# Attention and a mixing layer: layer-norm inputs and statistics of the next batch made by ScalarE instead of VectorE, with three orders of work changed beside them

**Profiler page.** The page is one execution under the profiler, slowest core; times in us unless marked ns, Lnnn a source line. Parts: engine busy times, 40 slices in busy tenths (PEclk is TensorE's granted clock), DMA queues, the critical chain, the costliest instruction groups (busy, mean ns, idle before and its releaser), DMA issues. The chain is left out here.

```text
span 2848.1 us, 35993 instructions
## 1 busy us (share of the span) xinstructions
PE 2670.5 (94%) x11376; PEld 1800.3 (63%) x11376; DVE 1782.4 (63%) x2761; ACT 1258.6 (44%) x1719; POOL 1425.2 (50%) x738
## 2 busy tenths in 40 slices
PE   5998999999899999989999998999679999999999
PEld 4655655565565566656556565665357777777777
DVE  5556456546645654564565456455388787878785
ACT  2444244334434433443443344344355565556554
POOL 2575466557545655754565565466523333333333
PEclk9999999999999999999999999999889999999999
DMA  3211021121112112111211211112212121212110
GB/s 104 59 38 36 23 72 34 30 64 40 34 25 75 31 30 65 42 34 27 75 31 30 65 42 34 27 45 68 85 53 74 58 75 57 75 57 75 55 64 30
DMA packets 89739, 145.06 MB, mean 51 GB/s; under 512 B 20096, under 2 KB 20608, under 8 KB 89600
## 3 DMA queue, kind: packets, MB, share of 16 engines
q1 hardware_dynamic: 89600, 143.19, 17.6%
HBM read 75.24 MB, written 33.81 MB: 38 GB/s over the span
## 5 line engine op out<-in xcount | busy, mean ns | idle before, releaser
L305 POOL TENSOR_TENSOR acc<-acc,probs 128x1024 f32<-128x1024 f32 x384 | 915.1, 2383 | 215.8 <-ACT probs L578 187.1
L394 DVE TENSOR_REDUCE half_max<-ps_max 128x1 f32<-128x512 f32 x1024 | 678.7, 686 | 517.1 <-PE ps_max L700 511.3
L578 ACT ACTIVATE probs<-ps_st 128x1024 f32<-128x1024 f32 x512 | 522.2, 1024 | 702.4 <-PE ps_st L721 677.0
L732 PE MATMUL ps_o<-probs,v 128*64 128x512 f32 x2048 | 474.2, 605 | 12.9 <-issue 12.9
L301 POOL TENSOR_TENSOR acc<-probs 128x1024 f32<-128x1024 f32 x64 | 157.4, 2460 | 626.4 <-ACT probs L578 626.4
L700 PE MATMUL ps_max<-kA,qA 128*128 128x512 f32 x1024 | 394.6, 425 | 66.3 <-DVE half_max L394 51.1
L720 PE MATMUL ps_st<-qA,kA 128*128 128x512 f32 x1024 | 419.7, 410 | 7.7 <-DMA qB<-max_row 2.4
L721 PE MATMUL ps_st<-qB,kB 65*128 65x512 f32 x1024 | 412.7, 403 | 0.0
L700 PEld LDWEIGHTS ps_max<-kA,qA 128*128 128x128 f32 x1024 | 192.4, 192 | 207.2 <-DVE half_max L394 95.9
L732 PEld LDWEIGHTS ps_o<-probs,v 128*64 128x64 f32 x2048 | 137.4, 138 | 284.5 <-issue 256.2
L720 PEld LDWEIGHTS ps_st<-qA,kA 128*128 128x128 f32 x1024 | 197.4, 193 | 76.0 <-ACT probs L578 33.5
(11 more groups left out here) (166 smaller groups left out, 4539.4 us busy)
## 6 DMA issues: line engine op xcount, KB each, us to landing
stage<-in_L_attn_x_dram SPq DMA_DIRECT2D x32, 512.0 KB, 5.7
qA<-qA SPq DMA_DIRECT2D x128, 128.0 KB, 2.2
kB<-kA SPq DMA_DIRECT2D x128, 128.0 KB, 2.3
o_scratch<-oT SPq DMA_DIRECT2D x128, 128.0 KB, 2.3
stage<-o_scratch SPq DMA_DIRECT2D x16, 1024.0 KB, 5.6
xc<-in_L_attn_x_dram SPq DMA_DIRECT2D x16, 1024.0 KB, 5.4
out_dram<-gate SPq DMA_DIRECT2D x64, 256.0 KB, 2.0
inv_cols<-inv_scratch SPq DMA_DIRECT2D x126, 128.0 KB, 2.8
```

The source lines that it names most:

```text
L305: pool.tensor_tensor(acc[:, :], acc[:, :], probs[:, j, :], ALU.add).then_inc(acc_done, 1)
L394: dve.tensor_reduce(half_max[:, r, kh:kh + 1], ps_max[(j + 1) % 2][:, :], AX_X, ALU.max).then_inc(max_done, 1)
L578: act.activation(probs[:, j, :], ps_st[j % 2][:, :], ACT.Exp).then_inc(exp_done, 1)
L732: ins = pe.matmul(ps_o[half * DH:(half + 1) * DH, :], v[:, j, hd * DH:(hd + 1) * DH], probs[:, j, half * HALF:(half + 1) * HALF], start=(j ...
```

**Old kernel.**

| | before |
|---|---|
| median of 3 runs | 2854.5 us (2852.35 to 2860.09) |
| profiled execution: its time, its span | 2849.87 us, 2848.1 us |
| TensorE matmuls (PE) busy | 2670.5 us (94%) |
| VectorE (DVE) busy | 1782.4 us (63%) |
| GpSimd (POOL) busy | 1425.2 us (50%) |
| ScalarE (ACT) busy | 1258.6 us (44%) |
| granted TensorE clock, mean over the span | 0.977 |

**Reference program.**

```python
x = L0_attn_x                                     # (8, 1024, 512) f32
x = x + attn(layernorm(x)); x = x + ffn(layernorm(x))

def layernorm(x): return (x - mean(x)) / sqrt(var(x) + 1e-5)       # over the last axis

def attn(x):                                      # 8 heads of 64
    qk = (x @ W_qk + b_qk).reshape(b, s, 8, 64, 2); q, k = qk[..., 0], qk[..., 1]
    v = (x @ W_v + b_v).reshape(b, s, 8, 64)
    p = softmax(einsum('bihd,bjhd->bhij', q, k) * 64 ** -0.5)
    o = einsum('bhij,bjhd->bihd', p, v).reshape(b, s, 512)
    return (norm(o @ W_out + b_out) * gamma + beta + x) * 2 ** -0.5

def ffn(x):
    xr, xk = (m * x + (1 - m) * shifted(x) for m in (mu_r, mu_k))  # shifted: one row later
    return sigmoid(xr @ W_r.T) * (square(relu(xk @ W_k.T)) @ W_v.T)
```

**Modification.**

- ScalarE makes all tiles of `xhat` of the next batch, as `Identity` with scale `rstd` and bias `shift`, between exponentials of the heads at places 5 and 6, and copies mean and `rstd` to `ln1_stats`. VectorE no longer does either, but for the first batch.
- GpSimd makes `shift` = -mean x rstd, two more operations per batch.
- In the head at place 7 ScalarE copies the sums (`store_sums`) ahead of the turned tiles 6 and 7, no longer behind them.
- In the same head TensorE issues the matmuls of `rows` 1 and 2 in the middle and ahead of the projection of q and k, no longer behind it; VectorE reduces two more maxima ahead of the low parts.

```diff
@@ -95,6 +95,8 @@
         rstd = sb("rstd", [P, TT])
         neg_half = sb("neg_half", [P, TT])
         eps = sb("eps", [P, TT])
+        neg_one = sb("neg_one", [P, TT])
+        shift = sb("shift", [P, TT])
 
         raw_area = probs[:, :, :].rearrange("p a b -> p (a b)")
         wqk_raw = raw_area[:, 0:KC * 2 * C].rearrange("p (k h d s) -> p k h d s", k=KC, h=HEADS, s=2)
@@ -131,6 +133,8 @@
         bn_step = sem("bn_step")
         eps_done = sem("eps_done")
         rstd_done = sem("rstd_done")
+        rstd_step = sem("rstd_step")
+        shift_step = sem("shift_step")
         half_set = sem("half_set")
         xhat_done = sem("xhat_done")
         xhatT_done = sem("xhatT_done")
@@ -284,13 +288,18 @@
                                    pattern=[[-1, P]], channel_multiplier=1).then_inc(ident_set, 1)
                 pool.memset(neg_half[:, :], -0.5).then_inc(half_set, 1)
                 pool.memset(eps[:, :], EPS).then_inc(half_set, 1)
-                pool.wait_ge(half_set, 2)
+                pool.memset(neg_one[:, :], -1.0).then_inc(half_set, 1)
+                pool.wait_ge(half_set, 3)
 
                 def rstd_of(b):
                     pool.wait_ge(bn_done, b + 1)
                     pool.tensor_tensor(rstd[:, :], mean_var[:, :, 1], eps[:, :], ALU.add).then_inc(eps_done, 1)
                     pool.wait_ge(eps_done, b + 1)
-                    pool.tensor_tensor(rstd[:, :], rstd[:, :], neg_half[:, :], ALU.pow).then_inc(rstd_done, 1)
+                    pool.tensor_tensor(shift[:, :], mean_var[:, :, 0], neg_one[:, :], ALU.mult).then_inc(shift_step, 1)
+                    pool.tensor_tensor(rstd[:, :], rstd[:, :], neg_half[:, :], ALU.pow).then_inc(rstd_step, 1)
+                    pool.wait_ge(shift_step, b + 1)
+                    pool.wait_ge(rstd_step, b + 1)
+                    pool.tensor_tensor(shift[:, :], shift[:, :], rstd[:, :], ALU.mult).then_inc(rstd_done, 1)
 
                 def add_probs(b, h, j):
 
@@ -440,12 +449,7 @@
                     reduce_max(b, h + 1, 3, 4)
                     if h >= 1:
                         invert_sums(b, h - 1)
-                    reduce_max(b, h + 1, 4, 10)
-                    if extra and place == 5:
-                        keep_stats(b + 1)
-                        for t in range(4):
-                            normalise(b + 1, t)
-                    reduce_max(b, h + 1, 10, 16)
+                    reduce_max(b, h + 1, 4, 16)
                     join_max(b, h + 1)
 
                 def late_v_head(b, h):
@@ -474,8 +478,6 @@
                     store_qk_lo(b, h + 1, 1)
                     for t in range(2, 4):
                         store_xT_lo(b + 1, t, turn_bank(t))
-                    normalise(b + 1, 4)
-                    normalise(b + 1, 5)
                     reduce_max(b, h + 1, 0, 2)
                     store_xT_lo(b + 1, 4, turn_bank(4))
                     reduce_max(b, h + 1, 2, 4)
@@ -483,8 +485,6 @@
                     reduce_max(b, h + 1, 4, 5)
                     store_xT_lo(b + 1, 5, turn_bank(5))
                     reduce_max(b, h + 1, 5, 7)
-                    normalise(b + 1, 6)
-                    normalise(b + 1, 7)
                     reduce_max(b, h + 1, 7, 16)
                     join_max(b, h + 1)
 
@@ -492,10 +492,10 @@
                     store_qk_lo(b, h + 1, 0)
                     for t in range(6, 8):
                         store_xT_lo(b + 1, t, turn_bank(t))
-                    reduce_max(b, h + 1, 0, 1)
+                    reduce_max(b, h + 1, 0, 3)
                     invert_sums(b, h - 1)
                     store_qk_lo(b, h + 1, 1)
-                    reduce_max(b, h + 1, 1, 7)
+                    reduce_max(b, h + 1, 3, 7)
                     store_v(b + 1, 0)
                     reduce_max(b, h + 1, 7, 9)
                     store_v(b + 1, 1)
@@ -543,6 +543,18 @@
                     act.wait_ge(wq_scaled, kc + 1)
                     act.activation(wqk_hi[:, kc, :, 0, :], wqk_raw[:, kc, :, :, 0], ACT.Copy).then_inc(wq_hi_done, 1)
 
+                def keep_stats(b):
+
+                    act.wait_ge(rstd_done, b + 1)
+                    act.activation(ln1_stats[:, bass.ds(b * TT, TT), 0], mean_var[:, :, 0], ACT.Copy)
+                    act.activation(ln1_stats[:, bass.ds(b * TT, TT), 1], rstd[:, :], ACT.Copy).then_inc(stats_kept, 1)
+
+                def normalise(b, t):
+                    if t >= XHATS:
+                        act.wait_ge(xhatT_done, 8 * b + t - XHATS + 1)
+                    act.activation(xhat[t % XHATS][:, :], xb[:, t, :], ACT.Identity, scale=rstd[:, t:t + 1],
+                                   bias=shift[:, t:t + 1]).then_inc(xhat_done, 1)
+
                 def store_xT_hi(b, t, turned):
                     act.wait_ge(xhatT_done, 8 * b + t + 1)
                     act.activation(xT_hi[:, :, t * P:(t + 1) * P], turned, ACT.Copy).then_inc(xT_hi_done, 1)
@@ -559,12 +571,15 @@
                     act.wait_ge(max_turned, 8 * b + h + 1)
                     act.activation(max_row[:, :], ps_max[0][0:TT, 0:P], ACT.Copy).then_inc(max_row_done, 1)
 
-                def store_o(b, h):
+                def store_sums(b, h):
 
                     act.wait_ge(sum_done, 8 * b + h + 1)
                     if h >= 1:
                         act.wait_ge(o_done, 8 * b + h)
                     act.activation(sums[:, :], ps_max[1][:, :], ACT.Copy).then_inc(sum_copied, 1)
+
+                def store_o(b, h):
+
                     act.wait_ge(pv_done, 8 * b + h + 1)
                     act.wait_ge(oT_free[h % 2], 128 * b + 16 + 32 * (h // 2))
                     act.activation(oT[h % 2][:, :], ps_o[:, :], ACT.Copy).then_inc(o_copied, 1)
@@ -596,30 +611,56 @@
                         store_qk_hi(b, h + 1, 0)
                     store_max_row(b, h)
                     if h >= 1:
+                        store_sums(b, h - 1)
                         store_o(b, h - 1)
                     if more:
                         store_qk_hi(b, h + 1, 1)
                     exponent(b, h, 0, TT)
 
+                def scaling_head(b, h):
+                    store_qk_hi(b, h + 1, 0)
+                    store_max_row(b, h)
+                    store_sums(b, h - 1)
+                    store_o(b, h - 1)
+                    store_qk_hi(b, h + 1, 1)
+                    exponent(b, h, 0, 4)
+                    keep_stats(b + 1)
+                    normalise(b + 1, 0)
+                    exponent(b, h, 4, 5)
+                    normalise(b + 1, 1)
+                    exponent(b, h, 5, 6)
+                    normalise(b + 1, 2)
+                    exponent(b, h, 6, 7)
+                    normalise(b + 1, 3)
+                    exponent(b, h, 7, 8)
+
                 def turning_head(b, h):
                     store_qk_hi(b, h + 1, 0)
                     store_max_row(b, h)
+                    store_sums(b, h - 1)
                     store_o(b, h - 1)
-                    for t in range(2):
-                        store_xT_hi(b + 1, t, turn_bank(t))
+                    store_xT_hi(b + 1, 0, turn_bank(0))
+                    normalise(b + 1, 4)
+                    store_xT_hi(b + 1, 1, turn_bank(1))
                     store_qk_hi(b, h + 1, 1)
                     store_xT_hi(b + 1, 2, turn_bank(2))
                     exponent(b, h, 0, 1)
                     store_xT_hi(b + 1, 3, turn_bank(3))
                     exponent(b, h, 1, 2)
+                    normalise(b + 1, 5)
                     store_xT_hi(b + 1, 4, turn_bank(4))
                     exponent(b, h, 2, 4)
                     store_xT_hi(b + 1, 5, turn_bank(5))
-                    exponent(b, h, 4, TT)
+                    exponent(b, h, 4, 5)
+                    normalise(b + 1, 6)
+                    exponent(b, h, 5, 6)
+                    normalise(b + 1, 7)
+                    exponent(b, h, 6, TT)
 
                 def early_v_head(b, h):
                     store_qk_hi(b, h + 1, 0)
                     store_max_row(b, h)
+                    store_sums(b, h - 1)
                     store_xT_hi(b + 1, 6, turn_bank(6))
                     store_xT_hi(b + 1, 7, turn_bank(7))
                     store_o(b, h - 1)
@@ -629,7 +670,9 @@
 
                 def head(b, h, last):
                     place = h % HEADS
-                    if place == 6 and not last:
+                    if place == 5 and not last:
+                        scaling_head(b, h)
+                    elif place == 6 and not last:
                         turning_head(b, h)
                     elif place == 7 and not last:
                         early_v_head(b, h)
@@ -897,11 +940,14 @@
                     rows(b, h + 1, 0, 1)
                     scores(b, h, 0, 1)
                     free_of_xhat(b + 1, 7)
-                    project_qk(b, h + 1, 1, 0, 12)
+                    rows(b, h + 1, 1, 2)
+                    project_qk(b, h + 1, 1, 0, 6)
```

(6 more changed lines are left out.)

**Effect.** Run time went down by 2.9%.

| | before | after |
|---|---|---|
| median of four runs | 2853.43 us (2852.05 to 2860.09) | 2771.2 us (2770.28 to 2776.32) |
| profiled execution: its time, its span | 2849.87 us, 2848.1 us | 2776.32 us, 2774.5 us |
| TensorE busy | 2670.5 us | 2641.1 us |
| VectorE busy | 1782.4 us | 1685.7 us |
| ScalarE busy | 1258.6 us | 1295.2 us |

The ratio is 0.9711, 95% interval 0.9691 to 0.9731: the change saves 82.2 us. The two profiled executions lie 73.6 us apart in span.

What follows compares the result with a forecast made beforehand. TensorE bounds the attention pass; less waiting for maxima (51.1 us) and copied sums (most of 8.9 us) plus 16 us of clock, at most 76 us, less about 11 us given back, gives 65 us: 2790 us, range 2774 to 2816 us.

Steps and rivals of the forecast that it cites:

- the main mechanism: Place-5 head: VectorE's four normalisations (8.13 us) between two row maxima make TensorE wait 5.36 us; the change removes them.
- the waiting time: TensorE's waits for maxima (37.5 us by seven turns, 13.6 us other) and most of 8.9 us for copied sums go.
- the 11 us: Delayed copies of turned tiles and GpSimd's sums finishing just in time give back about 11 us of the gain.
- ScalarE has room: About 0.60 us per 128x512 pass, 5 us more per batch, fits gaps where ScalarE waits for scores, off the path.
- the price of the slow clock: After the stall TensorE's matmuls take 0.63 us instead of 0.39 us; removing this saves 2.3 us per turn, 16 us.
- The counter-case: ScalarE waits for the deviation, exponentials queue behind; over 11 us per batch eats the gain, about 2870 us; chance slower 0.03.

**Why the prediction was wrong.**

The prediction was 2790 us, with 2774 to 2816 us as its range; 2771.2 us came, 2.8 us below the range. The direction and the main mechanism were right, and the gain was forecast as 65 us where it is 82.2 us. Heads are named by their place, 0 to 7, among the eight heads of a batch.

**The main cause of the gain** is that VectorE no longer holds four normalisations (8.13 us, and 9.8 us with two copies of statistics ahead of them) between two row maxima, in the middle of the head at place 5. With the normalisations and the statistics moved to ScalarE, and the orders at place 7 as before, the time fell from 2857.2 to 2786.6 us (ratio 0.9753, against 0.9711 for the whole change), and the seven place-5 heads went from 239.9 to 182.7 us. That it is the moment and not the engine was shown by leaving the work on VectorE, but in the gap behind the last maximum: 2779.5 us, ratio 0.9727. With two of the four tiles left between the maxima TensorE's wait there was 2.45 us instead of 5.36 us, and the time 2821.1 us (ratio 0.9869). How much of the cause is the place between the maxima, and how much that GpSimd's sums ran beside it and made it long, the runs do not part. The second cause is the orders in the head at place 7: alone they gave 2834.2 us (ratio 0.9915), with those heads at 280.1 us instead of 296.6 us.

**Right in size, partly by luck: the waiting time.** The prediction had TensorE wait 60 us less (51.1 us for maxima and 8.9 us for copied sums), with about 11 us given back by delayed copies and sums, so 49 us. By the windows of the heads at places 5, 6 and 7 TensorE's idle time fell by 48.2 us. But the 11 us did not come as forecast: TensorE waited for the copies of turned tiles 3.2 us and for GpSimd's sums 7.0 us after the change, as against 3.2 and 6.9 us before. In their place stand a DMA wait that was hidden before (2.4 us, now 9.4 us), 1.7 us of waiting for VectorE's low part of k, and 4.4 us of the 51.1 us of waiting for maxima, which lie in the first 65 us of the run and are the same after. That these come to about as much is luck.

**Right: ScalarE has room.** The estimate for one tile was 0.60 us, from a copy out of PSUM; the operation took 0.81 us from SBUF, a third more. It cost nothing that shows, as ScalarE waits for scores around it, and TensorE's waits for exponentials stayed at 1.6 us. The Trainium skill ("ScalarE: Activation LUTs", "What ACT_TABLE_LOAD costs") gives 186 ns, 93 ns for each scale or bias read from memory, and 0.833 ns per element in a row; with both, an estimate from that page is 0.80 us for 512 elements, and the trace agrees with 0.81 us.

**The step that failed: the price of the slow clock.** The prediction put it at 7 x 2.3 = 16 us; the traces show 26.2 us, for two reasons.

First, 2.3 us came from the ratio of two record durations, 0.39 and 0.63 us. Matmuls are pipelined, so that records overlap; the rate is in the distance of their starts. Timeline of TensorE before, inside the slow stretch:

```profile
991.18 0.63 PE L700 MATMUL ps_max<-kA,qA 128*128 128x512 f32 x1
991.61 0.63 PE L720 MATMUL ps_st<-qA,kA 128*128 128x512 f32 x1
992.04 0.63 PE L721 MATMUL ps_st<-qB,kB 65*128 65x512 f32 x1
```

Starts are 0.43 us apart, and 0.23 us at full clock (994.93 and 995.16 us). So 6.0 us cost 6.0 x (1 - 0.23/0.43) = 2.8 us per head, 19.5 us in seven; the windows show 19.6 us. Windows before, around the stall:

```profile
978.00:983.50 5.50, 5.50 (x24) 2.11 (x22) 5.50 (x5) 1.11 (x2) 5.34 (x3) 1.00 0.01 3
983.50:988.89 5.39, 0.03 (x2) 0.01 (x1) 5.39 (x5) 1.02 (x1) 3.92 (x2) 0.92 0.00 0
988.89:994.40 5.51, 5.51 (x13) 4.35 (x14) 2.34 (x4) 0.77 (x1) 0.00 (x0) 0.50 0.00 0
994.90:998.90 4.00, 4.00 (x19) 1.39 (x19) 2.36 (x4) 1.36 (x2) 3.52 (x2) 1.00 0.24 53
```

At a granted clock of 0.50, the 1.2 GHz level, 13 matmuls fit in 5.51 us, right behind 5.36 us in which TensorE stood still; then the clock is 1.00, the 2.4 GHz level, again. The Trainium skill ("TensorE: Matmul & The Clock Gate", "What's actually happening") has the clock halved by default and released by activity; the trace agrees, with 0.50 behind the stall.

Second, the sum counted the slow clock at place 5 alone. At place 7, waits of 1.27 and 1.30 us brought it too: four of the seven heads took some 43 us against 41.5 us, and with the orders at place 7 alone changed all seven ran at full clock. That is 6.6 us of busy time in the seven heads. So 16 us should have been 26.2 us; with 48.2 us of waiting and 1.7 us of busy time at place 6 that are not the clock's, the three heads make 76.1 us.

**What else stood against the range.** The sum was made on one profiled execution, at 2849.87 us, and taken off a median of 2854.5 us. The two profiled executions differ by 73.6 us in span, but the medians by 82.2 us: the one before was 3.6 us faster than its median, the one after the slowest of its four, 5.1 us above. The lower edge of the range left 80.5 us of gain. With 26.2 us for the clock the same sum would give about 2779 us, inside the range; what is left to 2771.2 us is the size of this spread between executions, whose cause no run shows.

**The counter-case did not come.** It was that ScalarE waits for the deviation, which now takes one more product on GpSimd, and that exponentials queue up behind it. GpSimd's additional product was done at 931.95 us in a head in which ScalarE asked for it at 940.0 us, and ahead of none of its 56 operations for the tiles did ScalarE stand idle.

**To carry to other kernels.**

A wait of the bounding engine costs more than its length when the engine's clock falls behind it: price a stall of TensorE as idle time plus the slow matmuls that follow, from the distance of starts and not from record durations, and look for slow windows at short stalls too. Before work goes to another engine, look for a gap in the queue that it stands in: four operations of 8.13 us between two maxima, beside another engine's sums, took 1.90 us a few microseconds behind them, and nearly the whole gain came without a second engine. An engine with long waits for the bounding one (ScalarE here) can take work at little cost, even where it is slower at it.

**What the runs showed of the hardware.**

A normalisation of 128x512 on VectorE took 0.53 us at its fastest. In the middle of the place-5 head of the kernel before, the first three of four took 2.70, 2.58 and 2.56 us, and the last, begun 0.2 us after GpSimd's row of sums had ended, 0.53 us. Meanwhile GpSimd's sums of some 2.45 us were no slower: five took 12.26 us before and six 14.67 us after the change, without these operations beside them. The Trainium skill ("SBUF — State Buffer", "Who interferes with whom") says that VectorE, in a mode that `tensor_scalar` and `copy` can enter, and GpSimd contend for a shared pair of ports, and that whoever issues first blocks the other for the whole instruction. The trace does not name the mode, but it agrees: some 2.6 us per tile is close to one sum. A copy of 128x8 took 1.69 us ahead of the tiles, and the one right behind it 0.16 us. It also went the other way: with the four tiles on VectorE in the gap behind the last maximum, they took 1.90 us together, and a product of 128x512 on GpSimd beside them 3.11 us instead of 1.27 us, in all seven turns (3.09 to 3.15 us).

The clock's fall after a short stop is not the same each time. In the heads at place 1, where TensorE stands some 2 us in each turn of the loop for nothing that the profile names ("issue"), a head took 28.0 to 28.6 us at full clock or 29.7 to 30.4 us at a mean of 0.94; of the six such heads three were slow in the profiled execution before, two after, none with the move to ScalarE alone and all six with the orders at place 7 alone. That these heads make the spread between executions is only argued; it was not tried.
